# A ring of 76 message buffers instead of 28 in the gathering stage of a graph network

**Trace summary.** One profiled execution on the slowest core, in us unless ns is written; L12 is line 12 of the kernel. 1 busy time (PEld: TensorE's weight loads), 2 busy tenths in 40 slices (PEclk: granted clock), 3 DMA queues, 4 the chain that ended last, 5 costly groups with the idle time before them and its releaser, 6 DMA issues. The chain is left out here.

```text
span 3072.1 us, 34243 instructions
## 1 busy us (share of the span) xinstructions
PE 2024.2 (66%) x11767; PEld 1113.0 (36%) x11767; DVE 1286.2 (42%) x2909; ACT 653.8 (21%) x1265; POOL 1549.9 (50%) x1528
## 2 busy tenths in 40 slices
PE   7624425335244253344889999987998999469994
PEld 3311111112111121122535555553555554347673
DVE  6345536547356374535222212113222122457775
ACT  3234425335345253322200000000000000300000
POOL 4277667677676676740046666653665666000000
PEclk8756656656555566556989999998999999689997
DMA  5434435435344353433064444346443443220000
GB/s 173 147 101 141 153 110 175 135 120 171 120 147 139 115 176 111 156 101 142 28 223 149 149 134 144 129 39 226 165 134 132 142 148 43 73 82 1 2 1 24
DMA packets 179700, 368.87 MB, mean 120 GB/s; under 512 B 38297, under 2 KB 115591, under 8 KB 171175
## 3 DMA queue, kind: packets, MB, share of 16 engines
q1 hardware_dynamic: 129144, 263.74, 23.8%
q0 software_dynamic: 48704, 101.21, 14.0%
q10 hardware_dynamic: 1646, 1.39, 0.2%
HBM read 232.54 MB, written 133.65 MB: 119 GB/s over the span
## 5 line engine op out<-in xcount | busy, mean ns | idle before, releaser
L872 POOL DMA_INDIRECT arena<-table_rel,key_rel x784 | 851.0, 1085 | 386.0 <-issue 233.0
L1452 POOL DMA_INDIRECT arena<-table_cut,src_at x648 | 626.0, 966 | 598.4 <-DMA table_cut<-cut 204.7
L960 PE MATMUL ps_out<-arena 128*128 128x400 f16 x1024 | 363.1, 485 | 619.3 <-ACT arena L986 283.4
L1581 PE MATMUL ps_out<-arena,cut 128*128 128x512 fp8e4 x3200 | 733.1, 388 | 33.8 <-issue 28.3
L1581 PEld LDWEIGHTS ps_out<-arena,cut 128*128 128x128 f16 x3200 | 316.8, 99 | 430.7 <-issue 78.6
L986 ACT ACTIVATE arena<-ps_out 128x800 fp8e4<-128x800 f32 x512 | 400.9, 835 | 302.4 <-PE ps_out L960 107.4
L960 PEld LDWEIGHTS ps_out<-arena 128*128 128x128 f16 x1024 | 82.7, 114 | 831.6 <-ACT arena L986 392.8
L891 DVE TENSOR_TENSOR arena<-iota,arena 128x1024 f16<-128x1024 f16 x196 | 134.9, 688 | 511.5 <-remote 242.3
L884 DVE SCALAR_TENSOR_TENSOR arena<-arena,keep_max 128x128 f32<-128x128 f32 x784 | 271.6, 346 | 56.9 <-DMA arena<-table_rel,key_rel 33.9
L900 DVE TENSOR_TENSOR arena<-iota,arena 128x1072 f16<-128x1072 f16 (+1 forms) x384 | 271.5, 707 | 0.0
L1187 PE MATMUL ps_out<-arena,cut 128*128 128x384 fp8e4 (+1 forms) x1500 | 215.2, 305 | 65.0 <-DVE cut L1147 36.7
(11 more groups left out here) (304 smaller groups left out, 1620.9 us busy)
## 6 DMA issues: line engine op xcount, KB each, us to landing
arena<-adjacency SPq DMA_DIRECT2D x64, 1600.0 KB, 9.2
adjacency<-arena SPq DMA_DIRECT2D x160, 320.0 KB
running_rows<-arena SPq DMA_DIRECT2D x392, 128.0 KB
arena<-adjacency_plain SPq DMA_DIRECT2D x50, 400.0 KB, 7.3
table_rel<-arena SPq DMA_DIRECT2D x25, 512.0 KB
arena<-table_rel,key_rel POOLq DMA_INDIRECT x784
arena<-table_cut,src_at POOLq DMA_INDIRECT x648
adjacency_plain<-adj SPq DMA_DIRECT2D x50, 128.0 KB
```

Of the source, the lines that this page charges most:

```text
L872: e.indirect_dma_start(message(t), None, table, bass.IndirectOffsetOnAxis(key[:, t:t + 1], 0)).then_inc(s_msg[t % both], 16)
L960: last = e.matmul(g.ps_out[:, u % 2, x * 512:x * 512 + KW], g.hot_low[:, q % 2, k, :, x], g.hot_spot[:, b % 2, k, :, x], start=True, stop= ...
L1452: e.indirect_dma_start(g.picked[:, w % 2 * BLOCKS + k, :, :].rearrange("p a f -> p (a f)"), None, g.table_cut, bass.IndirectOffsetOnAxis(g ...
L1581: last = e.matmul(g.ps_out[:, h, 0:512], g.cut[:, a, part, :], adj[:, a, :], start=a + part == 0, stop=a + part == NT)
```

**Old kernel.**

| what | before |
|---|---|
| time, median of 3 runs | 3060.2 us (3037.86 to 3064.41) |
| profiled execution: its time, its span | 3073.95 us, 3072.1 us |
| TensorE (matmul) busy | 2024.2 us, 66% |
| VectorE busy | 1286.2 us, 42% |
| ScalarE busy | 653.8 us, 21% |
| GpSimd busy | 1549.9 us, 50% |
| gathers of this stage (L872) | 784, from 143.5 to 1328.3 us |
| folds of this stage (L884) | 784, from 146.1 to 1347.4 us |

**Task.**

```python
h = jnp.maximum(_layernorm(x, axis=-1), 0.0)
hw = jnp.einsum('ni,rio->rno', h, weight)          # 8 relations and a self loop
msg = hw[rel, src] + bias[rel]                     # 100,000 edges
agg = jax.ops.segment_max(msg, dst, num_segments=n)
agg = jnp.where((in_deg > 0)[:, None], agg, 0.0)
x = x + jax.nn.relu(hw[-1] + agg + bias[-1])
```

**Patch.** The ring has 76 buffers: the 28 of before, then 24 in the node array H and 24 in the node array Z, neither of which is used otherwise in this stage. GpSimd's wait for a free buffer looks 76 steps back instead of 28. There are 38 message semaphores instead of 28; two neighbouring gathers raise the same one, and a fold waits until both have landed. The running buffers of the folds stay 28.

```diff
+SPARE = 24
+RING = 2 * HALF + 2 * SPARE
...
-    s_msg = [g.sem(f"msg{u}") for u in range(2 * HALF)]
+    s_msg = [g.sem(f"msg{u}") for u in range(RING // 2)]
...
     def message(t):
-        return g.msg[:, t % both // HALF, t % HALF, :]
+        u = t % RING
+        if u < both:
+            return g.msg[:, u // HALF, u % HALF, :]
+        return (g.H, g.Z)[(u - both) // SPARE][:, (u - both) % SPARE, :]
...
             for t in range(STEPS):
-                if t >= both and t % GROUP == 0:
-                    e.wait_ge(s_run, t - both + GROUP)
+                if t >= RING and t % GROUP == 0:
+                    e.wait_ge(s_run, t - RING + GROUP)
                 e.sem_inc(s_begun, 1)
                 e.indirect_dma_start(message(t), None, table,
-                                     bass.IndirectOffsetOnAxis(key[:, t:t + 1], 0)).then_inc(s_msg[t % both], 16)
+                                     bass.IndirectOffsetOnAxis(key[:, t:t + 1], 0)).then_inc(s_msg[t % RING // 2], 16)
...
             def step(t):
-                e.wait_ge(s_msg[t % both], 16 * (t // both + 1))
+                e.wait_ge(s_msg[t % RING // 2], 32 * (t // RING + 1))
```

**Effect.** Run time went up by 0.54%.

| | before | after |
|---|---|---|
| time, median of 26 runs | 3064.86 us (3037.86 to 3075.47) | 3079.16 us (3057.90 to 3098.02) |
| ratio, 95% interval | | 1.0054 (1.0035 to 1.0073) |
| profiled execution: its time, its span | 3073.95 us, 3072.1 us | 3070.97 us, 3069.1 us |
| first gather, last gather, last fold (starts) | 143.5, 1328.3, 1347.4 us | 138.8, 1293.2, 1335.3 us |

The kernel became slower by 14.3 us.

A forecast was written before the change was run, and what follows sets the result against it. VectorE's folds, held mainly by waits before the one-hot, set the stage's end; at most 54.7 us of waiting for gathers could return. Taking 25 us off about 3060 us, with the semaphore at zero, gave 3035 us, range 2985 to 3075.

The forecast's parts named there:

- GpSimd's 101.8 us of waiting for a free buffer mostly go: Gathering stage: a ring of 76 removes most of GpSimd's 101.8 us of waiting for a fold with the ring full.
- The folds wait 54.7 us for gathers, of which 25 us come off: VectorE's folds in the stage: 54.7 us of waiting for gathers is the most that can return; 25 us taken off.
- TensorE and ScalarE are held by stores, and the change touches none of this: Adjacency build: TensorE waits 283.4 us for ScalarE's eviction, ScalarE 285.5 and 104.6 us for stores; the change leaves these.
- GpSimd stands still because VectorE is held: Gathering stage: GpSimd's standing still was put down mostly to VectorE being held, with long waits before the one-hot.
- The strongest way to the other side: Gathers running on in stalls slow the stores: a tenth more on 285.5 + 104.6 us, kernel about 3079 us.
- The shared semaphore costs nothing: Folds: an even step waits for one gather more, but already waits for the sixth ahead to begin; priced at zero.

**Why the prediction was wrong.**

The kernel was forecast at 3035 us, 25 us faster, in a range of 2985 to 3075 us; it took 3079.16 us, and was slower by 0.54% (0.35% to 0.73%).

**Main cause.** The stage is held not by its stores but by its own gathers. While GpSimd issues them unbroken, one in 1.25 us, a matmul takes 2.8 us with 50 columns as with 400. VectorE, whose next one-hot matrix waits by the code for the matmuls of an earlier one, then works 10 us of 100 instead of 85. With no gathers after the first 76, and all stores in place, the kernel took 2708.62 us instead of 3073.32. The held stretches of both kernels begin when the folds have caught up with the gathers, and end once the ring is full and GpSimd has stopped. So GpSimd's pauses were not idle time to be won: a ring of 76 makes the held stretches fewer and longer, four with 475 us in all instead of ten with 479 us, and leaves VectorE's waiting in the stage as it was: 566.2 us before (511.5 at the one-hot, 54.7 at the folds) and 566.3 us after (535.1 and 31.2).

**Why it even lost.** With a deep ring GpSimd ends earlier, but more folds can be left behind its last gather. With the kernel cut off behind the stage, 76 buffers instead of 28 ended the gathers 26.1 us sooner and left 52.4 us more of folds in the profiled executions, and the mean of all executions on that chip rose by 16.3 us, about what the whole kernel lost (14.3 us). On another chip the mean rose by only 5.7 us, and an execution with 76 that took 1403.41 us, less than any with 28 there, had 11.7 us of folds behind its last gather instead of 72.8. In the one profiled execution of the whole kernel the two nearly balance: the gathers ended 30.4 us sooner, counted from the first, and the folds behind them took 42.1 us instead of 19.1. How many folds are left depends on where the last held stretch falls, so the gain of a ring need not be a steady function of its depth: with 52 the mean of the cut kernel was 10.3 us below that with 28.

Point by point:

- *GpSimd's 101.8 us of waiting for a free buffer mostly go.* Half right: they fell to 50.1 us, and one wait of 14.12 us stands under issue.
- *The folds wait 54.7 us for gathers, of which 25 us come off.* The size was right, 23.5 us came off. The step that failed is the one behind it, that this time comes off the end: VectorE's idle time at the one-hot rose by 23.6 us.
- *TensorE and ScalarE are held by stores, and the change touches none of this.* This step failed at the root. ScalarE's 390.1 us of waits that end at a remote event were read, by the code, as waits for stores. But only the first eviction into a buffer that was used before waits for a store. By the order of the evictions in the code, 342.6 of the 390.1 us, 50 of 57 waits, stand ahead of others, which wait for matmuls alone. In a held stretch after the change the profile records four of them as finished by 174 us, and their evictions begin at 217.82 and 223.42 us. With gathers of 64 bytes the held stretches stayed, so it is not the bytes of the gathers either.
- *GpSimd stands still because VectorE is held.* That is half of it; the other half is that VectorE is released because GpSimd stands still: in the first held stretch after the change the gathers stopped at 265 us, and VectorE came back at 276 us.
- *The strongest way to the other side: gathers run on in the stalls and slow the stores, 3079 us.* That time came out, but by luck, as the way was another: in a held stretch the DMA engines are busy at 0.22 and hardly a store is under way.
- *The shared semaphore costs nothing.* Right as far as measured: with 76 buffers and shared semaphores but the lead back at 28 the ratio to the kernel before was 1.0009 (0.9987 to 1.0030).

That the folds left over make the 14 us of the whole kernel was read from single traces of the cut kernels and agrees with their means on one chip; it was not separated from other effects of the deep ring by a run of its own. Single traces of the whole kernel do not decide it: the part behind the last fold took 1724.3 us before the change, 1733.5 after it and 1747.9 with the lead back at 28, though its code is the same. Why a ring of 52 came out shorter stays open.

**What to carry to other kernels.**

Before a deeper buffer is credited with a producer's waiting time, ask what happens elsewhere while the producer runs unbroken: compare stretches in which it runs with those just after it stopped. Where a consumer begins long after the recorded end of a matmul, with no other wait in the code, take the matmul as late and not the store behind it. A buffer that is refilled up to the end can also leave up to its whole depth of work to the consumer after the producer's last piece.

**What the runs showed of the hardware.**

- While GpSimd issued indirect gathers of 128 rows one after another, TensorE took 2.8 us for a weight load and matmul, with 50 columns as with 400; in the four held stretches of the changed kernel it was back at its usual pace 9 to 12 us after the end of GpSimd's last gather. Gathers of 64 bytes per row did the same as those of 512. In open stretches GpSimd made 66 gathers in 100 us and TensorE was not held, so it is not any gather that does it; what in the chip is shared was not found. The Trainium skill, page "SBUF — State Buffer", section "Who interferes with whom", says that TensorE waits for nobody at the ports of SBUF; no run here shows at which place TensorE is held, so the hold need not be there.
- A gather took 0.95 us in held stretches (75.92 us for 80) and 1.21 us in open ones (80.09 us for 66), in which VectorE works.
